# Modulation parts 2 and 3 summed on VectorE, the first loads reordered, the last token tile in halves

**Trace summary.** One profiled execution on the slowest core, in us unless ns is written; L12 is line 12 of the kernel. 1 busy time (PEld: TensorE's weight loads), 2 busy tenths in 40 slices (PEclk: granted clock), 3 DMA queues, 4 the chain that ended last, 5 costly groups with the idle time before them and its releaser, 6 DMA issues.

```text
span 3491.0 us, 45636 instructions
## 1 busy us (share of the span) xinstructions
PE 3443.2 (99%) x17196; PEld 2303.4 (66%) x17196; DVE 2211.4 (63%) x3722; ACT 1597.9 (46%) x3006; POOL 1627.0 (47%) x712
## 2 busy tenths in 40 slices
PE   7999999999999999999999999999999999999998
PEld 5778555555555555555555388888888888888786
DVE  5545877777777777777777288644444444443727
ACT  3211566666666666666666623322222222214544
POOL 1213789988989988899899800000000000001000
PEclk9999999999999999999999999999999999999999
DMA  6765655656555555555555645511111111113212
GB/s 233 213 193 178 169 107 111 121 109 125 106 121 111 110 119 116 118 111 120 112 104 119 142 155 174 165 30 31 30 30 30 30 30 30 30 42 123 98 62 88
DMA packets 194996, 370.49 MB, mean 106 GB/s; under 512 B 41920, under 2 KB 118976, under 8 KB 174336
## 3 DMA queue, kind: packets, MB, share of 16 engines
q0 software_dynamic: 37408, 203.97, 25.7%
q1 hardware_dynamic: 153952, 157.84, 16.3%
q10 hardware_dynamic: 3456, 6.29, 0.6%
HBM read 168.42 MB, written 64.87 MB: 67 GB/s over the span
## 4 chain that ended last, share of the span: by engine, by line
PE 96%; DVE 1%; DMA 1%; ACT 1%; issue 0%; SPq 0%; POOL 0%; ACTq 0%; DVEq 0%
PE att_scores L1075 16%; PE att_scores_T L1089 14%; PE gu_gate_acc L1656 14%; PE gu_up_acc L1656 14%; PE att_y_acc L1100 14%; PE qkv_qk_acc L595 5%; PE wo_acc L1373 5%; PE down_acc L1954 5%; PE down_acc L1940 5%; PE att_den_acc L790 2%; PE qkv_v_acc L578 1%; PE qkv_mod_acc L523 1%; ACT att_exp L979 0%; PE wo_h_T L1255 0%; ACT qkv_h_affine L335 0%; DMA qkv_wmod_lo<-in_wmod 0%
## 5 line engine op out<-in xcount | busy, mean ns | idle before, releaser
L1008 DVE TENSOR_REDUCE att_chunk_max<-att_scores 128x1 f32<-128x512 f32 x1984 | 1212.1, 680 | 342.3 <-PE att_scores L1075 342.3
L979 ACT ACTIVATE att_exp<-att_scores_T 128x512 f32<-128x512 f32 x2048 | 1049.7, 620 | 443.9 <-PE att_scores_T L1089 423.8
L918 POOL TENSOR_TENSOR att_exp_pair<-att_exp 128x2048 f32<-128x2048 f32 x256 | 1199.1, 4731 | 45.8 <-ACT att_exp L979 39.4
L1100 PE MATMUL att_y_acc<-att_exp,att_v_head 128*32 128x512 f32 x4096 | 497.0, 603 | 0.0
L1520 POOL DMA_DIRECT2D inter_scratch<-gu_inter x84 | 45.2, 538 | 853.9 <-DVE gu_inter L1414 853.9
L1075 PE MATMUL att_scores<-att_kq,att_q_stack 96*128 96x512 f32 x768 | 325.6, 428 | 1.3 <-DVEq L1054 0.7
L1075 PE MATMUL att_scores<-att_k_stack,att_q_stack 96*128 96x512 f32 x768 | 324.9, 426 | 0.4
L1089 PE MATMUL att_scores_T<-att_q_stack,att_k_stack 98*128 98x512 f32 x768 | 299.4, 412 | 2.8 <-ACT att_exp L979 2.3
L1089 PE MATMUL att_scores_T<-att_q_stack,att_kq 98*128 98x512 f32 x768 | 296.7, 406 | 0.7 <-ACT att_exp L979 0.7
L1582 ACT ACTIVATE gu_magnitude<-gu_value 128x512 f32<-128x512 f32 x88 | 55.7, 633 | 525.7 <-DVE gu_value L1614 525.7
L1613 DVE TENSOR_TENSOR gu_rounded<-gu_up_acc,gu_rounded 128x512 f32<-128x512 f32 x88 | 60.9, 692 | 327.0 <-PE gu_up_acc L1656 327.0
(11 more groups left out here) (230 smaller groups left out, 6097.6 us busy)
## 6 DMA issues: line engine op xcount, KB each, us to landing
att_exp_pair<-att_exp_pair POOLq DMA_DIRECT2D x128, 1024.0 KB, 7.1
att_q_stack<-q_scratch SPq DMA_DIRECT2D x72, 256.0 KB, 5.8
shared_raw<-in_wd_t POOLq DMA_DIRECT2D x34, 256.0 KB, 3.1
qkv_x_tile<-in_x SPq DMA_DIRECT2D x16, 512.0 KB, 4.1
q_scratch<-qkv_qk_out_hi POOLq DMA_DIRECT2D x32, 256.0 KB, 3.2
q_scratch<-qkv_qk_out_lo POOLq DMA_DIRECT2D x32, 256.0 KB, 4.7
qkv_wqkv_raw<-in_wmod POOLq DMA_DIRECT2D x8, 1024.0 KB, 7.5
qkv_wmod<-in_wmod POOLq DMA_DIRECT2D x8, 1024.0 KB, 8.5
```

Of the source, the lines that this page charges most:

```text
L918: nc.gpsimd.tensor_tensor(ps[PAIR_SLOT[j]][:], pr[2 * j % NP][:], pr[(2 * j + 1) % NP][:], ALU.add).then_inc(pair_done, 1)
L979: nc.scalar.activation(pr[k % NP][:, h * NB:(h + 1) * NB], stp[bank_of(u, c, GH * k + h)][:], ACT.Exp, scale=INV_SQRT_DH).then_inc(exp_don ...
L1008: nc.vector.reduce_max(cmax[c % 2][:, q:q + 1], turn_buffer(u, c, q)[:], AX.X).then_inc(sm_done, steps_done(u, q))
L1100: ins = nc.tensor.matmul(yp[h * DH:(h + 1) * DH, :], vg[c // QB % 2][:, k, :], pr[k % NP][:, h * NB:(h + 1) * NB], start=(k == 0), stop=(k ...
```

**Old kernel.**

| | us |
|---|---|
| median of 3 runs | 3494.24 |
| their range | 3490.64 to 3494.65 |
| the profiled execution's own time | 3492.64 |
| its span in the profile | 3491.0 |

**Task.**

```python
mod = (_silu(L0_c) @ L0_wmod).reshape(1, 6, 1, -1)      # [1, 1024] @ [1024, 6144]
sa, ca, ga, sb, cb, gb = (mod[:, i] for i in range(6))
ga = (2 * (ga >= 0) - 1) * maximum(abs(ga), 0.25)       # gb likewise
h = layernorm(x) * (1 + ca) + sa                        # x [1, 2048, 1024]
q, k, v = h @ Wq.T, h @ Wk.T, h @ Wv.T                  # 32 query heads, 8 key/value heads, head size 32
x = x + ga * (softmax(q @ k.T / sqrt(32)) @ v @ Wo.T + bo)
h = layernorm(x) * (1 + cb) + sb
inter = trunc(clip(silu(h / 128 @ w_gate.T) * (h / 128 @ w_up.T) * 128, -128, 127))   # 2752 columns
x = x + gb * trunc(clip(inter @ w_down.T * 128, -128, 127))
```

**Patch.** For parts 2 and 3 each slice of `wmod` is loaded in two halves of 1024 columns. VectorE multiplies a half by the partition's value of silu(c) and adds it to a running sum in `wmod_own`; when all eight slices are summed, TensorE adds the 128 partitions with one matmul of ones for each 512 columns. The halves follow the first eight Q and K chunks of a block one by one, then four each follow chunks 8 and 9; the partitions' sum, the copy and the transposes lie in the next block. The first loads: token tiles 2 and 3 come behind all slices of part 1, GpSimd's loads of weights beyond the first two wait until the last slice has landed, and normalisations, splits and square roots of the first four tiles are put in another order, with part 1's rows ahead of tiles 2 and 3. ScalarE's loads of `Wo` move behind its work of the last block. In the last stage the last token tile is accumulated in two halves of 256 columns in two banks, and each half is evacuated, clipped, rounded, gated, added and stored for itself.

```diff
@@ -151,7 +151,10 @@
         ones, crep = sb("ones_32", [P, 32], F32, offs[8]), sb("silu_c_rep", [P, FT, 32], F32, offs[9])
 
         wmod_0 = [hT_1[i // 2][0][:, i % 2] for i in range(NR - 1)] + [wmod_own[:]]
-        wmod_12 = [wraws[:].rearrange("p a k c -> p (a k c)"), wmod_own[:]]
+        GH2 = GW // 2
+        wmod_half = [wraws[:, i].rearrange("p k c -> p (k c)") for i in range(2)]
+        NHALF = 2 * FT
+        HALVES = [0, 1, 2, 3, 4, 5, 6, 7, 8, 12, NHALF]
         GH, SR = HQ // HKV, 3 * DH
         NTURN = GH * BT * (T // NB)
         ks0, qs0 = kq0[0:SR + 2, 0:T], kq0[0:SR + 2, T:2 * T].rearrange("p (h t) -> p h t", h=GH)
...
@@ -215,10 +218,9 @@
 
             return vp[(tt + 1) % 2]
 
-        def mod_place(b, m):
-
-
-            return (b - 1) * FT + m if 1 <= b < NG and 0 <= m < FT else None
+        def half_slices(b, m):
+
+            return [(b - 1) * NHALF + i for i in range(HALVES[m], HALVES[m + 1])] if 1 <= b < NG else []
 
         @block.sync
         def _(sp):
...
@@ -235,13 +237,15 @@
             sp.dma_start(ccol[:], c.rearrange("a (t p) -> p (a t)", p=P), allow_slow_non_contiguous=True).then_inc(c_loaded, 16)
             for k in range(FT):
                 load_wmod(k)
-                if k in (0, 1, 4, 6):
-                    load_x((0, 1, 4, 6).index(k))
+                if k < 2:
+                    load_x(k)
+            load_x(2)
+            load_x(3)
             for t in range(BT, TT):
                 load_x(t)
-                if t % BT == BT - 1 and t // BT >= 2:
-
-                    g = t // BT - 1
+                if t in (TT - 3, TT - 1):
+
+                    g = 1 if t < TT - 1 else 2
                     sp.wait_ge(mod_rows, g + 1)
                     for j in ((0, 1), (2, 3))[g - 1]:
                         sp.dma_start(mod_dram[g * GW + j * NB:g * GW + (j + 1) * NB].rearrange("(a n) -> a n", a=1),
...
@@ -277,6 +281,12 @@
             nc.gpsimd.affine_select(out=ident[:], in_=ident[:], compare_op=ALU.not_equal, fill=1.0,
                                     base=0, pattern=[[-1, P]], channel_multiplier=1).then_inc(ident_done, 1)
 
+            def load_half(n):
+
+                k, half = n % NHALF // 2, n % 2
+                pool.dma_start(wmod_half[half], wmod_view[1 + n // NHALF, k, :, half * GH2:(half + 1) * GH2]
+                               ).then_inc(wmod_loaded[half], 16)
+
             def load_w(m):
                 if m >= 2:
                     pool.wait_ge(w_split, m - 1)
@@ -292,7 +302,10 @@
                 pool.dma_start(wo.lo_dram[:, :, k, :], wo_lower[k % 2][:].rearrange("p (a n) -> p a n", n=NB)
                                ).then_inc(wo.lo_stored[k % 2], 16)
 
-            for m in range(AHEAD + 2):
+            for m in range(MV):
+                load_w(m)
+            pool.wait_ge(wmod_loaded0[(FT - 1) % NR], 16 * ((FT - 1) // NR + 1))
+            for m in range(MV, AHEAD + 2):
                 load_w(m)
             for b in range(QB):
                 for m, dst in enumerate(sequence(b)):
...
@@ -306,16 +319,14 @@
                     if b == QB - 1 and MK <= m < MK + FT - 1:
                         for k in ((0, 1) if m == MK else (m - MK + 1,)):
                             wo_lo(k)
-
-                    i = mod_place((cc + 2) // MT, (cc + 2) % MT)
-                    if i is not None:
-                        if i == 0:
-                            pool.wait_ge(w_split, MW)
-                        elif i == 1:
-                            pool.wait_ge(mod_used, FT)
-                        else:
-                            pool.wait_ge(mod_used, FT + i - 1)
-                        pool.dma_start(wmod_12[i % 2], wmod_view[1 + i // FT, i % FT]).then_inc(wmod_loaded[i % 2], 16)
+                    if b == 0 and m == MT - 1:
+                        pool.wait_ge(w_split, MW)
+                        load_half(0)
+                        load_half(1)
+                    for n in half_slices(b, m):
+                        if n + 2 < NHALF * (NG - 1):
+                            pool.wait_ge(mod_summed, n + 1)
+                            load_half(n + 2)
 
         @block.scalar
         def _(act):
...
@@ -327,13 +338,15 @@
                 act.wait_ge(var_done, t + 1)
                 nc.scalar.activation(s[t % 2][:, 1:2], s[t % 2][:, 0:1], ACT.Sqrt).then_inc(root_done, 1)
 
-            def affine(t):
+            def affine(t, then_root=None):
                 act.wait_ge(tr_done, t + 1)
                 if t >= 2:
                     act.wait_ge(h_split, t - 1)
                 for f in range(FT):
                     ins = nc.scalar.activation(aff[t % 2][:, f, :], transposed(t, f), ACT.Identity,
                                                scale=modT[:, 8 + f:9 + f], bias=modT[:, f:f + 1])
+                    if then_root is not None and f == FT // 2 - 1:
+                        root(then_root)
                 ins.then_inc(aff_done, 1)
 
             def v_out(t):
@@ -350,12 +363,10 @@
             root(1)
             weights_hi(0)
             weights_hi(1)
-            root(2)
-            root(3)
             act.wait_ge(mod_done, 1)
-            affine(0)
+            affine(0, then_root=2)
             affine(1)
-            affine(2)
+            affine(2, then_root=3)
             weights_hi(2)
             v_out(0)
             affine(3)
...
@@ -371,13 +382,6 @@
                 nc.scalar.copy(wo_high[k % 2][:], wo_raw[k % 2][:]).then_inc(w_hi, 1)
 
             for b in range(QB):
-                if b == QB - 1:
-                    act.wait_ge(mod_used, FT * NG)
-                    act.wait_ge(mod_done, NG)
-                    load_wo(0)
-                    load_wo(1)
-                    wo_hi(0)
-                    wo_hi(1)
                 for t in range(BT):
                     if b == 0:
                         weights_hi(AHEAD + 2 * t)
@@ -387,6 +391,11 @@
                         affine((b + 1) * BT + t)
                 for t in range(BT if b else 0):
                     v_out(b * BT + t)
+            act.wait_ge(mod_done, NG)
+            load_wo(0)
+            load_wo(1)
+            wo_hi(0)
+            wo_hi(1)
             for k in range(2, FT):
                 act.wait_ge(w_split, MW + k - 1)
                 load_wo(k)
...
@@ -435,10 +444,23 @@
 
             def mod_rows_out(g):
 
-                v.wait_ge(mod_used, FT * (g + 1))
+                v.wait_ge(mod_used, FT + g)
                 if g == 2:
                     v.wait_ge(row_stored, 32)
                 nc.vector.tensor_copy(rows[:], modp[:]).then_inc(mod_rows, 1)
+
+            def sum_half(n):
+
+                k, half = n % NHALF // 2, n % 2
+                total = wmod_own[:, half * GH2:(half + 1) * GH2]
+                v.wait_ge(wmod_loaded[half], 16 * (n // 2 + 1))
+                if k == 0:
+                    v.wait_ge(mod_used, FT + n // NHALF)
+                    nc.vector.tensor_scalar(total, wmod_half[half], cwork[:, 0, k:k + 1], None, ALU.mult).then_inc(mod_summed, 1)
+                else:
+                    v.wait_ge(mod_summed, n - 1)
+                    nc.vector.scalar_tensor_tensor(out=total, in0=wmod_half[half], scalar=cwork[:, 0, k:k + 1], in1=total,
+                                                   op0=ALU.mult, op1=ALU.add).then_inc(mod_summed, 1)
 
             def mod_columns(g):
 
...
@@ -478,12 +500,13 @@
             norm_tile(1)
             weights_lo(0)
             weights_lo(1)
-            norm_tile(2)
-            norm_tile(3)
             mod_rows_out(0)
             mod_columns(0)
-            for t in range(3):
-                split_tile(t)
+            norm_tile(2)
+            split_tile(0)
+            norm_tile(3)
+            split_tile(1)
+            split_tile(2)
             weights_lo(2)
             split_tile(3)
             weights_lo(3)
...
@@ -508,11 +531,13 @@
                             norm_tile(nxt)
                         else:
                             split_tile(nxt)
-                    if mod_place(b, FT - 1) is not None:
-                        if m == FT:
-                            mod_rows_out(b)
-                        if m == FT + 1:
-                            mod_columns(b)
+                    if b >= 2:
+                        if m == 0:
+                            mod_rows_out(b - 1)
+                        if m == 1:
+                            mod_columns(b - 1)
+                    for n in half_slices(b, m):
+                        sum_half(n)
 
         @block.tensor
         def _(pe):
...
@@ -524,6 +549,13 @@
                                             start=(k == 0), stop=(k == FT - 1))
                 last.then_inc(mod_used, 1)
 
+            def modulation_sum(g):
+                pe.wait_ge(mod_summed, g * NHALF)
+                for j in range(4):
+                    last = nc.tensor.matmul(modp[32 * j:32 * j + 32, :], ones[:], wmod_own[:, j * NB:(j + 1) * NB],
```

(89 more changed lines are left out.)

**Outcome.** The edit hardly moved the run time (-0.34%).

The changed kernel takes 3480.55 us (median of 10 runs, 3477.60 to 3487.79) against 3492.83 us before (10 runs, 3490.16 to 3499.00). The ratio is 0.9966 with a 95% interval of 0.9956 to 0.9976: faster by 12.3 us. The forecast was 22.1 us.

A forecast was written before the change was run, and what follows sets the result against it. TensorE was taken to set the pace where the change acts (busy 142.9 of 145 us); 14.8 + 4.2 - 1.5 + 2.5 + 2.1 = 22.1 us off 3494.2 gave 3472 us, range 3464 to 3481.

The forecast's parts named there:

- Fewer matmuls: Parts 2 and 3 of the modulation: 14 of TensorE's 16 matmul groups go, 1.06 us each, saving 14.8 us.
- The two copy waits: Before transposing each result, TensorE's 2.1 us standstill for the copy goes twice, with the copy a chunk ahead: 4.2 us.
- Waits of TensorE for VectorE: Last eight slices of a part, paced by loads: 1.5 us allowed for TensorE's waits, VectorE's 67.8 + 39 fitting 145 us.
- The first loads: At the start: modulation columns about 5 us sooner, but two normalisations and four splits queue on VectorE; 2.5 us gained.
- The last tile: At the end: chain behind the last matmul 6.4 to about 3.2 us, extra matmuls cost 1.1; net 2.1 us gained.
- The strongest way to the other side: VectorE's slice sums delay evacuations and normalisations; all 39 us reach TensorE, ending near 3510 us; no separate chance given.
- The price of the sums: On VectorE: 32 added operations on 1024 columns at about 1.22 us, like the subtraction of that size, 39 us.

**Why the prediction was right in its direction and too large by 10 us.**

The time of 3480.55 us lies inside the range of 3464 to 3481 by less than half a microsecond, and a second measurement of the same kernel, 3481.70, outside. That is luck as much as foresight: the gain was 12.3 and not 22.1 us, one loss of the changed kernel was forecast too small and another not at all.

**Main cause of the gain.** TensorE sets the pace in the stage of modulation and projections, and the change takes 14 of 16 groups of modulation matmuls off it, with two waits of 2.11 us for a copy. With the two small parts of the change alone (other order of the first loads, last token tile in halves) the kernel gained 5.2 us (3488.76 against 3493.95 us, ratio 0.9985, 0.9976 to 0.9994); the whole change gained 12.3 (3480.55 against 3492.83 us, ratio 0.9966, 0.9956 to 0.9976).

**Main cause of the shortfall.** TensorE waits 5.9 us for VectorE's sums where 1.5 were forecast, and 6.7 us of lead are lost where attention starts, which the forecast did not have.

**Fewer matmuls, 14.8 us forecast: right.** A Q chunk with its group took 6.7 us before (130.17 to 136.87) and a chunk without one takes 5.5 us after (four from 103.35 to 125.40), so 14 of them are worth 16 us or a little more. The two copy waits, 4.2 us, went as forecast.

**Waits of TensorE for VectorE, 1.5 us forecast: the first step that failed.** They measured 3.14 + 2.75 = 5.9 us before the two partition sums, and the granted clock read 0.66 behind one of them, which cost another 1.7 us (the 24 matmuls behind it took 7.34 instead of 5.63 us). Transposes waited 1.9 us longer over blocks 1 and 2. The forecast added busy times (67.8 + 39 of 145 us; measured 100.7) and concluded that they fit. The sum fits, the order does not: eight half slices are left for the last two chunks and the values; they come at the pace of their loads (those of part 2 in 22.3 us from the first to the last start, 2.0 to 4.1 us from one to the next), and the evacuations and the next normalisation stand behind them. Two ways round it were tried. With the partition sums a chunk later the waits for them vanished, but a transpose waited 2.59 us for its normalisation and the first scores 3.67 us for the K rows; the kernel took 3482.84 us. With the halves spread over all chunks TensorE waited 9.8 us for normalisations instead. VectorE has no room in its deadlines there, though it is busy for only 69% of the time: between 112 and 257 us it stands still itself, 17.0 us for loads of half slices and 14.1 us for ScalarE. More buffers for the halves, the obvious remedy, were not tried.

**Attention's start, not in the forecast at all: the largest miss.** The lead was 14.2 us at the end of the last block's values and 7.5 us in attention's units (13.1 and 8.4 us in a second profile). GpSimd stands still for 1.68 us ahead of its last stores of Q, the signal that lets ScalarE start its exponentials comes behind these stores, TensorE waits 2.42 us for the first exponential where it waited 0.40 us before, and behind that wait its clock reads 0.50 to 0.83 for 15 us, the lower of its levels (1.2 instead of 2.4 GHz) for most of them; before it read 1.00. With the signal given by ScalarE itself, and nothing else changed, the clock stayed at 1.00, 14.0 of 15.6 us reached attention and the kernel took 3476.40 us against 3481.70 (the intervals of the two overlap). The loads in halves bring the halt to this place: with the modulation wholly on TensorE, splitting the same loads into 32 instead of 16 brought a halt of 1.43 us, a wait of 2.13 us and a clock of 0.53, and took back 4.1 us of lead. It did not move when 24 instructions were added ahead of it. In all nine profiles it stands before the 131st transfer that GpSimd issues: with 32 loads for the modulation that is the store of the last Q rows, with 16 it lies in attention (at 562.85 us in the kernel before, about 0.7 us beyond GpSimd's usual wait there), and TensorE has no wait of its own near it. The transfer of the same work in the changed kernel, its 147th, has no halt. So the place of the halt among the transfers is shown. Why it falls there is not: the queue has moved about 13,600 packets by then with either number of loads, so that a count of transfers and one of packets fit alike. Taking two of these loads off GpSimd's queue, which should bring the last stores ahead of the halt, was prepared but gave no time.

The Trainium skill, "DMA: Bandwidth & Descriptors", section "SWDGE vs HWDGE vs iDMA", says that GpSimd builds the descriptors of its own transfers in software and appends them to rings. That fits a halt whose place is set by the transfers and not by the instructions; no run here shows the rings.

**The first loads, 2.5 us forecast: right.** The modulation's columns came 4.6 us sooner, and 2.5 us were left at the first Q chunk, since VectorE's normalisations and splits then queue.

**The last tile, 2.1 us forecast: 1.6.** The extra matmuls cost 0.9 us (1.1 forecast). The chain in half width is shorter by 2.5 and not 3.2 us: an operation of VectorE on 256 columns took 0.43 us where one on 512 took 0.70, so a fixed part stays.

**The strongest way to the other side,** all 39 us of VectorE's sums on TensorE's path, did not come, as TensorE waited 5.9 us of it. **The price of the sums,** 39 us at 1.22 us each, came out right in total, 38.9, because two misses cancel: 28 took 1.282 us and 4 took 0.744 us. The Trainium skill, "VectorE: DVE Perf Modes", section "Mode 2×_2P — use both read ports for one tensor", says that the mode in which both read ports serve one tensor is open only to an operation whose second operand is no tensor. The trace agrees: multiplying by a value per partition took 0.744 us for 1024 columns, multiplying and adding to a second tensor 1.282 us.

In terms of the lead, from the two profiles: 2.7 us at the start of block 1, plus 16 for the groups, 4.2 for the copies and 0.6 for a set of transposes that now lies behind the values, less 5.9, 1.7 and 1.9 for the waits and the clock, is 14.0 at the end of the last values, where 14.2 was measured. Attention's start takes 6.7, the last tile gives 1.6. The rest is not explained by the change: the profile of before has a low clock of its own near the end of attention, worth 4.9 us, and 2.9 us go in small steps elsewhere; 14.2 - 6.7 + 4.9 - 2.9 + 1.6 = 11.1 us, the difference of the spans. The terms that belong to the change give 9.1 us (14.2 - 6.7 + 1.6); the other 3 us of the measured 12.3 stay unexplained.

**What to carry to other kernels.**

When work moves from the engine that sets the pace to one with idle time, look at the deadlines and not the sums of busy time: what stands behind the new work on that engine, when its last piece can be done at the pace of its loads, and which wait of the first engine comes next if this one is taken away. A gain of one stage is only kept if the other engines enter the next stage as early as the one that sets the pace; look at the hand-over for signals that hang on something unrelated, such as a queue of stores. A wait of 2 to 3 us of TensorE can cost two to three times itself through the clock behind it (6.7 and 4.7 us of lead behind 2.42 us here), and another of the same length only itself.

**What the runs showed of the hardware.**

- The granted clock fell behind a wait of TensorE of 2.42, 2.42, 2.39 and 2.38 us at the start of attention in all four profiles with GpSimd's late signal and the sums on VectorE (the changed kernel twice, the partition sums a chunk later, 24 more instructions on GpSimd), and behind one of 2.13 us with the modulation on TensorE and its loads in halves. Behind 1.7 us with ScalarE's early signal it held once (1.00) and read 0.69 once (350 to 355 us). Two waits of 2.11 us in the middle of the projections left it at 1.00 in the kernel before; with the small parts of the change alone the first of the same two waits was followed by 0.69 (180 to 185 us). In the changed kernel's first profile a wait of 3.14 us left it at 1.00 and one of 2.75 us was followed by 0.66. So the length of the wait alone doesn't decide it.
- GpSimd stood still before its 131st transfer in each of nine profiles, for nothing that the profile shows: 1.43 to 1.68 us in the seven with 32 loads of 512 KB, where it is a store at 353 to 364 us, and about 0.7 us beyond its usual wait in the two with 16 loads of 1 MB, where it is a transfer of attention at 561 to 563 us. 24 more instructions ahead of it did not move it.
- A 256-column matmul with a new 128 x 128 weight load each time has a pitch of 0.129 us (88 in 11.32 us), against 0.237 us for 512 columns: halving the columns costs 9% here, where a weight load takes 0.19 us and is mostly hidden.
